# The last image's 16 card scatters move from the end of the decay stage to the head of the closing mixture's GpSimd program

**Trace summary.** How to read it: one execution, slowest core, us unless ns; L and a number is a source line. 1 busy time by engine, 2 the same in 40 slices (tenths; PEclk the granted TensorE clock), 3 DMA queues, 4 the chain that set the end, 5 groups by cost and what they waited for, 6 DMA issues and landing times. The chain is left out here.

```text
span 4059.3 us, 61561 instructions
## 1 busy us (share of the span) xinstructions
PE 3247.7 (80%) x20139; PEld 1599.4 (39%) x20141; DVE 2898.6 (71%) x6216; ACT 2078.5 (51%) x3674; POOL 1683.6 (41%) x2076
## 2 busy tenths in 40 slices
PE   2579999999999999999919996288778888548883
PEld 0212333333323322333217885155555555435552
DVE  7578888888888888888526664767777777456664
ACT  3327666776777777667717774012211222147771
POOL 2111232333332333332245555136666665437771
PEclk9769999999999999999959998599999999779995
DMA  2021121121222111221022332001111111033336
GB/s 85 23 42 26 29 41 39 39 41 41 41 41 41 32 28 30 41 39 40 12 84 92 105 104 70 11 22 39 39 40 38 41 39 34 27 117 103 105 99 262
DMA packets 124083, 225.51 MB, mean 56 GB/s; under 512 B 36304, under 2 KB 44744, under 8 KB 123672
## 3 DMA queue, kind: packets, MB, share of 16 engines
q1 hardware_dynamic: 84568, 142.33, 13.9%
q0 software_dynamic: 33664, 69.27, 5.5%
q10 hardware_dynamic: 5536, 9.99, 0.7%
HBM read 116.99 MB, written 104.50 MB: 55 GB/s over the span
## 5 line engine op out<-in xcount | busy, mean ns | idle before, releaser
L1219 ACT ACTIVATE b_probs<-b_ps_s 128x512 f32<-128x512 f32 x2048 | 1181.8, 596 | 588.9 <-PE b_ps_s L1272 550.0
L1006 DVE TENSOR_REDUCE b_maxes<-b_ps_m 128x1 f32<-128x1024 f32 x1024 | 1217.9, 1215 | 261.7 <-PE b_ps_m L1260 252.4
L1272 PE MATMUL b_ps_s<-b_qs,b_ks 99*128 99x512 bf16 x2048 | 780.8, 384 | 27.7 <-ACT b_probs L1219 7.7
L1260 PE MATMUL b_ps_m<-b_ks,b_qs 96*128 96x512 bf16 x2048 | 630.0, 389 | 49.5 <-DVE b_maxes L1006 29.6
L1284 PE MATMUL b_ps_o<-b_probs,b_vs 128*32 128x512 f32 x4096 | 545.5, 604 | 34.9 <-ACT b_probs L1219 25.2
L1272 PEld LDWEIGHTS b_ps_s<-b_qs,b_ks 99*128 99x128 bf16 x2048 | 197.3, 97 | 814.2 <-ACT b_probs L1219 665.4
L928 POOL DMA_INDIRECT slots_in<-b_xn,b_slot x256 | 250.2, 977 | 357.1 <-ACT b_probs L1219 311.8
L1902 POOL DMA_INDIRECT pair_rows<-e_y_out,e_xin x284 | 281.5, 991 | 131.4 <-issue 84.4
L2531 POOL DMA_INDIRECT cards_in<-d_cards,d_slot x256 | 252.4, 986 | 175.7 <-DVE d_slot L2809 89.8
L2463 POOL DMA_INDIRECT d_y<-slots_out,d_slot_now x256 | 246.4, 963 | 143.3 <-DVE d_inner L2694 71.0
L1260 PEld LDWEIGHTS b_ps_m<-b_ks,b_qs 96*128 96x128 bf16 x2048 | 191.6, 99 | 226.9 <-DVE b_maxes L1006 92.0
(11 more groups left out here) (492 smaller groups left out, 6230.3 us busy)
## 6 DMA issues: line engine op xcount, KB each, us to landing
b_qs<-b_q_parts SPq DMA_DIRECT2D x96, 256.0 KB
e_xin<-cards_in SPq DMA_DIRECT2D x71, 260.0 KB, 2.8
c_xin<-slots_in SPq DMA_DIRECT2D x71, 256.0 KB, 2.6
slots_out<-c_y_out SPq DMA_DIRECT2D x71, 256.0 KB, 2.0
f_pairs<-pair_rows SPq DMA_DIRECT2D x32, 512.0 KB, 8.0
b_q_parts<-b_qparts SPq DMA_DIRECT2D x16, 768.0 KB
a_x<-in_x_dram SPq DMA_DIRECT2D x8, 1024.0 KB, 11.1
out_dram<-f_turned ACTq DMA_DIRECT2D x16, 512.0 KB, 6.7
```

What stands on the lines that cost most here:

```text
L1006: nc.vector.tensor_reduce(maxes[:, kv, u:u + 1], ps_m[:, u % 2], AX.X, ALU.max).then_inc(m_free, 1)
L1219: nc.scalar.activation(probs[:, s % PROBS, j * HALF:(j + 1) * HALF], ps_s[:, j % 2], ACT.Exp).then_inc(exp_done, 1)
L1260: last = nc.tensor.matmul(ps_m[:, u % 2, half * HALF:(half + 1) * HALF], qs[0:STACK, buffer, h * PX + qt * P:h * PX + qt * P + P], ks[0:ST ...
L1272: nc.tensor.matmul(ps_s[:, j % 2], ks[0:rows, parity, kv * PX + tt * P:kv * PX + tt * P + P], qs[0:rows, parity, h * PX + half * HALF:h * ...
```

**Timings so far.**

| what | us |
|---|---|
| median of 3 runs (4060.07 to 4063.54) | 4060.47 |
| the profiled execution's own time | 4061.09 |
| its span | 4059.3 |
| TensorE matmul busy | 3247.7 (80%) |
| VectorE busy | 2898.6 (71%) |
| ScalarE busy | 2078.5 (51%) |
| GpSimd busy | 1683.6 (41%) |

**Task.**

```python
t = t + _L3_attn_ref(_ln_t(t), ...)          # the decay stage
t = t + _L3_ffn_ref(_ln_t(t), Wg, bg, W1, b1, W2, b2)   # the closing mixture
x = _from_tokens(t, x)

def _L3_ffn_ref(x, Wg, bg, W1, b1, W2, b2):
    scores = jnp.einsum('bne,ex->bnx', x, Wg) + bg
    topk_vals, topk_idx = jax.lax.top_k(scores, TOP_K)        # TOP_K = 2
    gates = jax.nn.softmax(topk_vals, axis=-1)
    h = jax.nn.gelu(jnp.einsum('bne,xeh->bnxh', x, W1) + b1, approximate=False)
    expert_out = jnp.einsum('bnxh,xhe->bnxe', h, W2) + b2
    ...
    return jnp.einsum('bnx,bnxe->bne', combine, expert_out)
```

**Change tried.** The tiles that hold the cards and their slots are made outside both stages and passed to both. The decay stage no longer issues the last image's 16 scatters, nor waits for them: of that image's buffer it waits for those of the 7 images before. The cards stage's GpSimd program issues them behind its three constants, and SyncE waits for them, as well as for the pads, before it loads the first block.

```diff
 def cards_stage(...):                     # now with cards, slot
...
             sp.wait_ge(plan, PLAN_STEPS)
             sp.wait_ge(padded, 16 * E)
+            sp.wait_ge(last_sent, 16 * 2 * TILES)
             for j in range(MAX_BLOCKS):
                 load_x(j)
...
             pool.iota(pad_i[:], [[SLOTS, E], [1, BT]], base=PAIRS, channel_multiplier=BT).then_inc(const, 1)
+
+            last = (IMAGES - 1) % 2
+            for i in range(2 * TILES):
+                nc.gpsimd.indirect_dma_start(
+                    out=cards_in, out_offset=bass.IndirectOffsetOnAxis(ap=slot[:, last, i:i + 1], axis=0),
+                    in_=cards[:, last, i // TILES, i % TILES], in_offset=None).then_inc(last_sent, 16)
 
             for j in range(MAX_BLOCKS):
                 pool.wait_ge(x_in[j % RING_X], 16 * (j // RING_X + 1))
...
 def decay_stage(...):                     # now with cards, slot
...
-        cards = sb("d_cards", [P, 2, 2, TILES, CARD])
...
-        slot = sb("d_slot", [P, 2, 2 * TILES], U32)
...
-                if isinstance(n, int) and n == IMAGES:
-                    scatter(n - 1, 1 - parity, 0, 2 * TILES)
 
             pool.wait_ge(step, TABLE_STEPS)
             images(pool, body)
-            for k in range(2):
-                pool.wait_ge(scattered[k], 2 * TILES * 16 * IMAGES // 2)
+            pool.wait_ge(scattered[0], 2 * TILES * 16 * IMAGES // 2)
+            pool.wait_ge(scattered[1], 2 * TILES * 16 * (IMAGES // 2 - 1))
...
+            cards = sb2("cards", [P, 2, 2, TILES, CARD])
+            cards_slot = sb2("cards_slot", [P, 2, 2 * TILES], U32)
```

More of the change, by code:

```diff
@@ L1768, in _, with cards_stage @@
             turn_y(MAX_BLOCKS - 1)
-def cards_stage(nc, route, cards_in, pair_rows, nothing, ident, W1, b1, W2, b2):
+def cards_stage(nc, route, cards, slot, cards_in, pair_rows, nothing, ident, W1, b1, W2, b2):
     hidden = W2.shape[1]
@@ L1837, in cards_stage @@
         padded = sem("e_padded")
+        last_sent = sem("e_last_sent")
         x_in = [sem(f"e_x_in{k}") for k in range(RING_X)]
@@ L2218, with decay_stage @@
 MIX_COLS = 3 * P
-def decay_stage(nc, T, route, slots_out, cards_in, ident, dram):
+def decay_stage(nc, T, route, cards, slot, slots_out, cards_in, ident, dram):
     with ExitStack() as ctx:
@@ L3146, in conv_attention_mixtures @@
                       dram["L2_ffn_W2"], dram["L2_ffn_b2"], gated=True)
-        decay_stage(nc, T, route, slots_out, cards_in, ident, dram)
-        cards_stage(nc, route, cards_in, pair_rows, nothing, ident, dram["L3_ffn_W1"], dram["L3_ffn_b1"],
-                    dram["L3_ffn_W2"], dram["L3_ffn_b2"])
+        with ExitStack() as two_stages:
+            sb2, _, _ = allocator(nc, two_stages)
+            cards = sb2("cards", [P, 2, 2, TILES, CARD])
+            cards_slot = sb2("cards_slot", [P, 2, 2 * TILES], U32)
+            decay_stage(nc, T, route, cards, cards_slot, slots_out, cards_in, ident, dram)
+            cards_stage(nc, route, cards, cards_slot, cards_in, pair_rows, nothing, ident, dram["L3_ffn_W1"],
+                        dram["L3_ffn_b1"], dram["L3_ffn_W2"], dram["L3_ffn_b2"])
         closing_stage(nc, T, pair_rows, ident, out)
```

**Estimate beforehand.** The prediction took GpSimd, alone at work from 3538.26 to 3568.45 us, to bound the change of stage. 24.7 us won less about 2 for contention gave some 23 off: 4037.5 us, 8 times in 10 between 4033.5 and 4043.5.

**Effect.** New time over old: 0.9952, so close to no change.

The changed kernel took 4044.67 us (median of 5 runs, 4040.91 to 4049.76), the kernel before 4063.54 us in the same 5 rounds (4060.07 to 4067.39): 18.9 us less, a ratio of 0.9952 with a 95% interval of 0.9938 to 0.9965. Both kernels spread by 7 to 9 us over their five runs. The profiled execution took 4045.32 us, its span 4043.6.

A forecast was written before the change was run, and what follows sets the result against it.

The forecast's parts named there:

- the mechanism that the prediction named: Between VectorE's last slots and the closing mixture only GpSimd works, issuing 16 scatters in 20.7 us; the change ends the stage without them.
- with 5.5 us for the change of stage the next one starts at about 3543.8, 24.7 us earlier: End of the decay stage: its last work becomes the slots at 3538.26, followed by 5.5 us before the next stage.
- Contention: Start of the closing mixture: scatters (DMA share 0.15) beside the spare blocks and weights (0.86) delay the pads 1 to 2 us.
- The new wait: Before the first card load: scatters land some 25 us in, pad writes hold until 27.7 us, so it should not be last.
- the rival that the scatters starve behind the bulk writes: Closing mixture's preparation: last scatter lands over 52 us in, or GpSimd issues slower; about 4063 us; chance of slower 0.02.
- Beyond the first load nothing changes: After the first card load: the mixture's blocks and the closing stage shift as a whole.

**Why the prediction was right or wrong.**

**The main cause.** What the change won is the time in which GpSimd alone issued the last image's 16 scatters between two stages, with no other engine computing. From VectorE's last slots to the first instruction of the mixture it was 30.19 us and became 7.96. With all 16 scatters put back and only the wait for their landing moved, the kernel was as slow as before (ratio 0.9997, 0.9988 to 1.0007); with 8 of the 16 put back it lost 10.5 of the 18.9 us again. So the mechanism that the prediction named holds, and its direction; the size was off, 18.9 us between the medians where 23 had been forecast, and the time, 4044.67 us, lies outside the range of 4033.5 to 4043.5.

**The step that failed: "with 5.5 us for the change of stage the next one starts at about 3543.8, 24.7 us earlier".** The prediction read a change of stage of 5.5 us behind the scatters' landing, took it for a constant that follows whatever comes last, and set it behind VectorE's last slots. In the changed kernel the next stage starts 7.96 us after the slots, so 22.2 us are won and not 24.7. The 5.5 us were not even right for the kernel before: the landing time of 2.3 us counts from a scatter's start, not from its end, so the last card had landed at 3561.96 and not 3562.95, and the change took 6.49 us. The greater part is GpSimd's drain, the DRAIN instruction at the end of its program in the decay stage, which the prediction didn't see, as the timeline shows only a gap there. It took 5.29 us behind the 16 scatters and 9.29 us without them, and began 2.3 us before the slots were written. In the changed kernel GpSimd is therefore still the engine that holds the change of stage, not VectorE. Begun later by a wait for the slots, the drain took 9.29 us again and the next stage started 10.53 us after the slots, so it is on the path. Why it is longer without the scatters stays open.

**Contention: right in kind, low in size for the changed kernel's profile alone.** Forecast were 1 to 2 us for the pads, as the scatters would share the DMA engines with the write of the spare blocks; in the changed kernel's profile the first card load came 30.62 us into the stage instead of 27.67, 2.95 us later. Of this, 2.64 us are in the write of the spare blocks, 14.06 us instead of 11.42, at a DMA share of 0.87 where it was 0.86: the share hardly rose, and what was added took time. With the scatters held back until that write had landed it took 11.89 us. Two more kernels have all 16 scatters at the new place, with GpSimd's drain begun later or memsets ahead of it: there the write took 12.84 and 12.71 us, and the first load came 29.47 and 29.49 us into the stage, 1.8 us later than before. So the forecast covers two profiles of three, and the third is 1 us above it. The Trainium skill, page "DMA: Bandwidth & Descriptors", section "SWDGE vs HWDGE vs iDMA", says that DMAs started by different engines end on the same 16 DMA engines and interleave; the traces agree, with 12.71 to 14.06 us for the write beside the 16 scatters against 11.01 to 11.89 without them.

**The new wait: right, by a small margin.** The forecast was that the scatters land some 25 us into the stage, ahead of the pads at 27.7, and so cost nothing. They landed at 26.7 us (3569.83 less 3543.12) and the pads at 29.8, so the rival that the scatters starve behind the bulk writes and land over 52 us in did not come about: the longest landing was 7.2 us. The forecast counted 20.7 us for the 16, which was the width of the window read; they took 19.9 us before (3540.73 to 3560.61) and 22.0 after, mostly as one of them took 2.44 us instead of 0.96. The margin was 3.1 us here; in the two other kernels with all 16 there it was 0.8 and 2.6. Where the scatters were made to start 16 us into the stage, they did become the last wait, and 12.2 us were lost.

**The starting point.** The forecast was counted from 4060.47 us, the median of three runs. In the five rounds beside the changed kernel the kernel before had 4063.54 us, and in 24 runs 4066.16, from 4060.07 to 4072.7. 3.1 us of the 7.2 between forecast and measurement are this, and the other 4.1 the smaller gain. Either alone would have left the time inside the range: 4063.54 less 23 is 4040.5, and 4060.47 less 18.9 is 4041.6. The medians don't fix the gain closely, as the interval of their ratio stands for 14 to 25 us; that it is smaller than forecast is read from the profiles. In them, the change of stage is 2.5 us short and the contention 1.0 us above the 2 that were counted in the changed kernel's own (within them in the two others); the rest is within the spread.

**"Beyond the first load nothing changes" held for the program, not for the profiled execution.** From the first card load to the last result scatter it took 393.24 us instead of 387.40. Over eight profiles of these kernels this stretch lies between 387.4 and 397.3 us without following the change: the longest is that of the kernel with all 16 scatters at their old place. GpSimd issues 284 result scatters there, 277 of them 0.3 us behind the one before in the kernel before, so it sets the pace, and their own time is what differs, as the view of that line shows (ns: shortest/median/longest), before and after:

```profile
L1902 POOL DMA_INDIRECT pair_rows<-e_y_out,e_xin x284: 954/960/1476, 3615.8 to 3982.6; - x142
```

```profile
L1910 POOL DMA_INDIRECT pair_rows<-e_y_out,e_xin x284: 953/958/1642, 3593.5 to 3966.0; - x142
```

The medians agree, the sums are 281.5 and 287.2 us. In each of the two executions, as in all eight, 66 of the 284 ran beside a VectorE copy of a block's weights (128x896, 0.63 us) for at least 200 ns; these took on average 114 ns more than 955 ns before and 211 ns more after, those beside no copy 13 and 10 ns more. Over the eight profiles it is 114 to 269 ns beside a copy and 9 to 13 without one, and the sums, 281.5 to 291.3 us, follow the length of the stretch to within 0.5 us. How the two streams fall upon each other differs from run to run, and these 10 us can make much of the spread. That the copy is the cause is read from the overlap and was not tried apart. The Trainium skill, page "DMA: Bandwidth & Descriptors", section "SWDGE vs HWDGE vs iDMA", says that VectorE in its two-port mode locks GpSimd out of the memory in which it writes descriptors; what the overlap shows agrees with that, though no run here shows that the copy is in that mode.

**What to carry to other kernels.**

Work that one engine issues alone between two stages is worth moving beside the next stage's preparation, as far as that preparation ends later anyway: here 16 scatters of 1.26 us went under a preparation of 28 us, and 19.3 us were won in the profiles, contention already taken off. In the three profiles with all 16 there they landed 0.8 to 3.1 us before the pads: that is the room that was left. Before adding up, look for what really holds the change of stage: a gap on the timeline can be the drain of the engine that issued the DMAs, and its length can change with the move, here from 5.29 to 9.29 us. And lay the range around the spread of many runs of the kernel before, not around three.

**What the runs showed of the hardware that was not expected.**

GpSimd's drain at the end of a block took 4.07, 4.64 and 5.29 us behind 1, 8 and 16 indirect scatters that followed a pause of 7 us, 0.082 us more for each. That holds for this place alone: in the kernel before, the drain behind the 256 scatters of an earlier block took 2.52 us, and that of the closing mixture ended 5.6 us behind the last of 284. At the end of the decay stage it took 9.29 us in the four kernels without the last image's scatters, the same within 5 ns, whether it began 0.2 or 3.2 us after the last landing, and memsets ahead of it changed nothing. In each of these four one of the moved scatters took 2.4 to 4.2 us instead of 0.96, around the time at which the pads are written. In each, a load of 8 KB on the queue that the profile calls instruction (q14) had begun 2.4 to 2.5 us before that scatter ended; in the kernel with one scatter in the decay stage it began 0.2 us before the last scatter ended, and none was long. In the kernel with 8 there, all scatters were issued before the pads. Whether the load holds the scatter, and whether either has to do with the drain, was not tried.
